# Two-layer graph network on one core: one transpose moved ahead, one load issued later, attention cut into four equal pieces

**Trace summary.** How to read it: one execution, slowest core, us unless ns; L and a number is a source line. 1 busy time by engine, 2 the same in 40 slices (tenths; PEclk the granted TensorE clock), 3 DMA queues, 4 the chain that set the end, 5 groups by cost and what they waited for, 6 DMA issues and landing times.

```text
span 455.1 us, 13560 instructions
## 1 busy us (share of the span) xinstructions
PE 412.3 (91%) x5585; PEld 324.7 (71%) x5585; DVE 382.1 (84%) x856; ACT 249.7 (55%) x410; POOL 104.1 (23%) x161
## 2 busy tenths in 40 slices
PE   8698898899989999799988999899999999979972
PEld 7587786867967697767966588776978577657631
DVE  1478899988899998998898988997899979988823
ACT  2285655664546664566547655476646645426242
POOL 0202011311014411260112510252112710132162
PEclk9798999999999999999999999999999999989987
DMA  6959269995897769996999969997698559951311
GB/s 191 233 190 248 90 170 243 248 252 158 222 245 210 213 177 263 239 239 177 239 233 220 204 178 263 254 231 180 198 249 219 187 152 223 244 128 48 95 46 46
DMA packets 90749, 89.24 MB, mean 196 GB/s; under 512 B 8256, under 2 KB 82496, under 8 KB 90688
## 3 DMA queue, kind: packets, MB, share of 16 engines
q1 hardware_dynamic: 89712, 87.92, 80.0%
q10 hardware_dynamic: 976, 0.46, 0.4%
HBM read 84.15 MB, written 4.19 MB: 194 GB/s over the span
## 4 chain that ended last, share of the span: by engine, by line
PE 57%; DVE 27%; ACT 6%; issue 6%; POOL 1%; DMA 1%; SPq 0%; DVEq 0%; POOLq 0%
PE h_ps L399 17%; PE bank_u L413 15%; DVE masked L784 6%; DVE p_t L794 6%; DVE adj_t L805 5%; PE s_ps L369 3%; PE s_ps L376 3%; PE s_ps L375 3%; ACT score L571 3%; PE s_ps L379 3%; PE bank_e L320 2%; DVE masked L778 2%; PE bank_e L350 2%; DVE h L846 2%; PE bank_e L413 2%
## 5 line engine op out<-in xcount | busy, mean ns | idle before, releaser
L575 ACT ACTIVATE masked<-masked,neg_max 128x1024 f32<-128x1024 f32 x64 | 73.6, 1150 | 80.5 <-DVE neg_max L784 80.5
L399 PE MATMUL h_ps<-x_rep,p_t 32*128 32x129 f32 x3072 | 100.6, 276 | 7.2 <-issue 7.2
L413 PE MATMUL bank_u<-adj_t,x 128*128 128x512 f32 x224 | 102.1, 603 | 3.7 <-ACT x L598 3.4
L784 DVE CUSTOM_DVE_ANT_0 masked<-score,masked 128x1024 f32<-128x1024 f32 x64 | 80.0, 1250 | 29.2 <-ACT score L571 28.6
L399 PEld LDWEIGHTS h_ps<-x_rep,p_t 32*128 32x128 f32 x3072 | 92.4, 188 | 16.9 <-issue 15.5
L571 ACT ACTIVATE score<-s_ps 128x1024 f32<-128x1024 f32 x64 | 65.4, 1022 | 56.9 <-PE s_ps L379 44.0
L805 DVE STREAM_TRANSPOSE adj_t<-adj_quad 128x1024 f32<-128x1024 f32 x64 | 78.1, 1228 | 1.9 <-DMA adj_quad<-in_adj_dram 1.7
L794 DVE STREAM_TRANSPOSE p_t<-masked 128x1024 f32<-128x1024 f32 x64 | 77.7, 1214 | 0.6
L413 PEld LDWEIGHTS bank_u<-adj_t,x 128*128 128x128 f32 x224 | 41.7, 194 | 49.2 <-issue 44.4
L712 POOL TENSOR_SCALAR var_eps<-mv 128x4 f32<-128x4 f32 x32 | 9.5, 297 | 210.3 <-DVE mv L835 210.0
L778 DVE TENSOR_SCALAR masked<-adj_nat 128x1024 f32<-128x1024 f32 x64 | 44.0, 688 | 7.1 <-DMA adj_nat<-in_adj_dram 2.4
(11 more groups left out here) (100 smaller groups left out, 516.6 us busy)
## 6 DMA issues: line engine op xcount, KB each, us to landing
adj_nat<-in_adj_dram SPq DMA_DIRECT2D x64, 512.0 KB, 6.7
adj_quad<-in_adj_dram SPq DMA_DIRECT2D x256, 128.0 KB, 4.2
x_rep<-in_x_dram SPq DMA_DIRECT2D x96, 128.0 KB, 4.8
x_nat<-in_x_dram SPq DMA_DIRECT2D x30, 128.0 KB, 5.0
out_dram<-z SPq DMA_DIRECT2D x56, 64.0 KB, 1.8
out_dram<-x1b SPq DMA_DIRECT2D x6, 64.0 KB, 1.7
x_nat<-in_x_dram ACTq DMA_DIRECT2D x2, 128.0 KB, 3.2
b_sb<-in_L_gnn_bias_dram SPq DMA_DIRECT2D x2, 64.0 KB, 5.7
```

Source lines behind the costliest of these rows:

```text
L399: mm = pe.matmul(h_ps[:, a, 0:F + 1], p_t[group, half, (a + s) % Q * T + t, :], rows_x, start=(c == 0), stop=(c == C - 1))
L413: mm = pe.matmul(dst[:], x1[:, m, :], adj_t[:, (j * 2 + half) % RING, m, :], start=(m == 0), stop=(m == T - 1))
L575: nc.scalar.activation(masked[:, i % 2], masked[:, i % 2], ACT.Exp, scale=-1.0, bias=neg_max[:, j % 2, i:i + 1]).then_inc(exp_ready, 1)
L784: nc.vector.tensor_tensor_reduce(masked[:, i % 2], score[:, kept(i)], masked[:, i % 2], -1.0, TOP, ALU.add, ALU.min, neg_max[:, j % 2, i:i ...
```

**Old kernel.**

| | before |
|---|---|
| median of 3 runs | 455.79 us (454.99 to 456.32) |
| the profiled execution | 456.91 us, span 455.1 us |
| TensorE matmul busy (PE) | 412.3 us, 91% of the span |
| VectorE busy (DVE) | 382.1 us, 84% |
| ScalarE busy (ACT) | 249.7 us, 55% |
| GpSimd busy (POOL) | 104.1 us, 23% |
| chain that ended last | PE 57%, DVE 27%, ACT 6%, issue 6% |
| main DMA queue | 87.92 MB, 80.0% of 16 engines' span |
| instruction queues | 0.72 MB in 44 packets, 0.14 MB in 17 |

**Task.**

```python
# layer 0: attention
Xp = einsum('bnf,fo->bno', x, W_a)
A = einsum('bno,bmo->bnm', Xp, Xp)
mag = norm(A, axis=2, keepdims=True)
A = A / (mag * swapaxes(mag, 1, 2))
e = where(A >= 0, A, -0.2 * A)
att = softmax(where(adj > 0, e, -9e15), axis=2)
h = elu(einsum('bnm,bmf->bnf', att, x) + bias0)
x = layernorm(x + h)
# layer 1
out = einsum('bnm,bmo->bno', adj, einsum('bni,io->bno', x, weight)) + bias1
x = layernorm(x + out)
```

**Patch.** In slot 3 of matrices 1 to 7 VectorE transposes the fourth tile of exponentials before it transposes a tile of adj, and no longer after. SyncE issues the load of x for matrix j + 2 in slot 6 and no longer in slot 4. TensorE does the first half's attention of matrices 1 to 7 in pieces of 8 groups in slots 4, 5, 6 and 7, where it had 12, 14 and 6 groups in slots 4, 5 and 6. In slot 7 the piece stands ahead of the layer-1 product. Matrix 0 keeps its pieces.

```diff
@@ sync @@
-                    if i == 4 and j + 2 < B:
+                    if i == 6 and j + 2 < B:
                         if j > 0:
                             sp.wait_ge(x_used, j * 2)
@@ tensor @@
-                        attend(j, 0, 0, 12)
+                        attend(j, 0, 0, 8)
                         if last and nxt:
                             project(j - 2, 1)
                     if i == 5:
-                        attend(j, 0, 12, 26)
+                        attend(j, 0, 8, 16)
                         if nxt:
                             prep_xsT(j + 1, 0)
                     if i == 6:
                         aggregate(j - 1, 0, HT, T)
-                        attend(j, 0, 26, C)
+                        attend(j, 0, 16, 24)
                         if nxt:
                             prep_xsT(j + 1, 1)
                     if i == 7:
+                        attend(j, 0, 24, C)
                         aggregate(j - 1, 1, 0 if nxt else HT, T)
@@ vector @@
+                    if i == 3:
+                        transpose_p(j, i)
                     if nxt or i < T - 1:
                         for m in turns[j * T + i]:
                             transpose_adj(m)
-                    transpose_p(j, i)
+                    if i != 3:
+                        transpose_p(j, i)
```

**Estimate beforehand.** TensorE was taken to bound the kernel from each matrix's fourth slot on. Terms of 6.5 + 2.4 = 8.9 us, less about 1.5 us, gave 455.8 - 7.4 = 448.4 us, with a range of 443.5 to 454.0 us.

**Outcome.** Slower: a run takes 1.2% more time than it did.

The change makes the kernel slower: 461.99 us (median of 6 runs, 458.92 to 463.83) where the kernel before takes 456.06 us (median of 6, 454.43 to 458.09). The ratio is 1.0125, with a 95% interval of 1.0083 to 1.0168. The profiled execution of after has a span of 459.5 us; before it was 455.1 us. Medians count every run, while ratios and their intervals leave out executions in a slower state, over 1.5% above the fastest of the same kernel, and by that measure the profiled execution of before (456.91 us) was one of them.

A forecast was written before the change was run, and what follows sets the result against it.

The forecast's parts named there:

- equal pieces only gain: First-half attention in slots 4 to 7: pieces of 8 groups gain about 2.4 us, with total matmul work unchanged.
- 21.4 us of waits for scores: VectorE's idle time in the stretch, about 3 us for each matrix, claimed enough to keep up with a 1.2 us earlier start.
- the swap is worth 6.5 us: Slot 3: fourth tile of exponentials ready some 1.2 us earlier; five of TensorE's six waits shrink, the sixth vanishes, about 6.5 us.
- smaller pieces shorten the gaps, 2.4 us: TensorE's attention: shorter matmul bursts and the moved transfer save a third of 7.2 us of gaps, about 2.4 us.
- 1.5 us covers the places where VectorE then sets the pace: Deduction of about 1.5 us from the gain, for places where VectorE or a late adj row then sets the pace.
- the strongest way to the other side: x's rows, issued two slots later, delay transposes and adj rows, some 1.5 us for six matrices; near 458 us; slower: 0.08.

**Why the prediction was wrong.**

**The main cause of the slower kernel is where the pieces of attention were put.** TensorE runs its list in order. In slot 5 stands a set of transposes (`prep_xsT`) that must wait until VectorE has emptied the PSUM bank by its addition into z, and VectorE gets there at a time of its own, after 20 us of nearly unbroken work from slot 2's masked maximum on. Before the change 26 of 32 groups of attention ran ahead of that point; with equal pieces 16 do. TensorE then stood idle for 1.7 us at that point in each of five matrices, and the ten groups ran later, where it has no idle time. A matrix took 53.6 us where it had taken 51.2 us, or up to 53.3 us with a gap, that is, idle time of TensorE in attention for which the profile names no releaser. The pieces alone, with neither the swapped transposes nor the later load, made the kernel 2.4% slower, 464.0 us where before took 453.9 us. The swap and the later load with the old pieces took 446.5 us, 1.5% less than before, so the equal pieces cost 2.8% beside them, 2.5 us for each matrix. Of these 2.5 us, 1.2 us is the longer wait for z's bank, and 0.9 us a longer wait one slot earlier, where `project` needs a bank that VectorE still reads and only 8 groups stand ahead of it instead of 12. The last 0.4 us is TensorE's busy time, which grew for the same instructions; no run shows why. Emptying z's bank earlier, with the equal pieces kept, brought the time to 1.002 of before, and putting 26 groups ahead of that point again to 1.000. Each gives back some 1.0 to 1.3 of the 2.8 points; in both the wait in slot 4 stayed at 1.6 us.

**That equal pieces only gain, since total matmul work is unchanged, the last piece ends in time and VectorE can keep up out of 21.4 us of waits for scores: this is the step that failed.** The prediction set a gain of 2.4 us against the pieces and nothing for what moving ten groups behind slot 5's transposes costs. Both facts it gave are right: TensorE was busy 49.7 and 49.9 us in a matrix, and VectorE did not wait for the last piece when it came to collect the result. But they don't bear on the price. The sum of VectorE's idle time is right for the whole stretch and says nothing of the stretch that counts. Its waits for scores lay in slots 6, 7, 0 and at the start of slot 2. From there to slot 5's addition into z it was busy 20.0 of 20.2 us in the changed kernel, while its waits for scores outside this stretch rose to 30.7 us. Idle time in one part of a cycle can't be spent in another when the two engines meet in both. What was needed to see it was in the trace before. In a matrix without a gap VectorE's addition into z, and TensorE's last attention and first transposes (L350), stood like this:

```profile
140.93 0.69 DVE L868 TENSOR_TENSOR z<-bank_e,x1b 128x512 f32<-128x512 f32 x1
```

```profile
138.01 3.59 PE L399 MATMUL h_ps<-x_rep,p_t 32*128 32x129 f32 x112
141.67 0.66 PE L350 MATMUL bank_e<-ident,xp 128*128 128x128 f32 x4
```

Attention ended at 141.60 us and z at 141.62 us: the margin was nil. In the other four matrices it was 0.2 us at most, with the gaps, and one wait of 0.99 us of VectorE for a row of adj, taken off. The equal pieces took 2.5 us of work out of it (80 matmul records at 31 ns).

**That the swap is worth 6.5 us, 1.2 us for a matrix: the wait shrank as said and the gain did not arrive by that way.** TensorE's wait for the fourth transposed tile fell by 1.12 us. But VectorE's list up to its later work was as long as before, so TensorE, starting earlier, waited 0.73 and 0.36 us at the next two banks. With the swap alone the period of a matrix without a gap fell by 0.2 us. That kernel took 447.6 us all the same where before took 453.8 us. That this is near the predicted 6.5 us is luck: in its trace, gaps of 1.05, 2.07, 0.92 and 2.56 us that before has are gone. Why they are gone is not shown.

**That smaller pieces shorten the gaps, 2.4 us: in the trace they did, and by more.** They went from 7.2 us to none. The gain was swallowed by the new waits.

**That 1.5 us covers the places where VectorE then sets the pace: far too little.** The two new waits on VectorE add up to 16.6 us in five matrices.

**That the later load of x might cost, the strongest way to the other side: it did not.** Alone it gave 0.992 of before, and in the changed kernel the waits of VectorE for rows of adj are 2.6 us against 2.4 us. The kernel's 462 us lies on the side of that rival, but not by its mechanism.

**What to carry to other kernels.**

When two engines take turns at being the slow one, cut the period where they meet and ask for each stretch who is busy throughout; work moved from a stretch where an engine has time to one where it has none can lengthen the period by all of it (here 2.5 us moved, and 2.4 to 2.6 us more for each matrix), though the engine's total and its list of waits look harmless. Before work is moved on an engine that runs in order, look at the waits that are not in the profile yet: for each semaphore between the old and the new place, how long before the engine's arrival did it open? A shortened wait is worth only what is left after the next one: a wait shortened by 1.12 us gave 0.2 us here. So a gain has to be followed to the end of the period.

**What the runs showed of the hardware.**

TensorE's gaps, the idle time with no releaser in the profile, are 0.15 to 2.6 us long from 60 to 410 us. Counted in TensorE's records, all gaps of the eight kernels stand at eight places, and each of these shows a gap in at least two of the kernels, whatever the time. Timeline rows of the matrix at 245 us, first before, then with the load of x two slots later and nothing else:

```profile
246.39 0.82 PE L399 MATMUL h_ps<-x_rep,p_t 32*128 32x129 f32 x18 [2.07 <-issue]
```

```profile
244.80 0.82 PE L399 MATMUL h_ps<-x_rep,p_t 32*128 32x129 f32 x18 [1.80 <-issue]
```

Both end 18 records before the end of the piece, and the same place has 1.46 us in the changed kernel with its pieces dealt out as 8, 18, 0 and 6 groups. Between the gaps of matrices 1, 3, 4 and 5 before the trace counts 2780, 1518 and 1262 records of matmuls and weight loads, and about 2788 to the next one in matrix 7. That is near 11, 6, 5 and 11 times 256, with a remainder of 1.0 to 1.4% each time. Two other gaps, 0.29 us at 57.1 us and 0.72 us at 446.2 us, don't fit this spacing. The page shows instruction traffic of its own, 0.72 MB in 44 packets, about 16 KB each, and the kernel's 11170 records of TensorE are 43.6 times 256. So TensorE may be waiting for its next block of instructions in long runs of short matmuls, which go through in 31 ns each (96 records in 2.96 us). No run here changed the instruction traffic alone, so this is argued and not shown.

What makes a gap vanish is open. The kernel with the swapped transposes alone, with 1.4 us of waits for VectorE in slots 4 and 5 of each matrix, shows none from matrix 2 to 6, against 4.0 us before, as if a short wait gave the time back. But the kernel with pieces 8, 18, 0 and 6 keeps its 1.46 us although it has waited 0.34 and 1.62 us for VectorE shortly before, and in matrix 7 the swapped transposes alone show nothing of a gap of 2.56 us, while with the later load added it is still 1.27 us long, with the same waits ahead of it in that matrix.

The Trainium skill, "Runtime: NRT & Kernel Launch", section "Instruction fetch mechanics", says that each engine's instruction memory is refilled in blocks of 16 KiB, or 256 instructions, by a DMA queue of its own, and that crossing a block is mostly hidden. The packet size and the spacing here agree with the block. If the gaps are such crossings, most of the 44 were hidden here too, but not those in the long attention pieces, where 0.6 to 2.6 us showed in five places.
